# Causal masks by VectorE additions instead of mask products, and the down projection's output scaled by ScalarE and GpSimd

## The edit

The mask products of both kinds are taken out. For the row maxima, a diagonal piece is reduced by one `tensor_tensor_reduce` that adds a wider mask and takes the minimum of the negated sums, writing them back to PSUM. For the transposed scores, VectorE adds the mask to the first 128 queries of both heads in PSUM, and ScalarE's exponential waits for that addition. In the feed-forward block, ScalarE scales the down projection by the row scale, and GpSimd multiplies by the column scale before it adds the residual.

```diff
@@ -584,8 +584,8 @@
     rdenom = sb("rdenom", [P, C])
     attnT = sb("attnT", [P, 2, C])
     go = sb("go", [P, 1])
-    mask_keys = sb("mask_keys", [P, P], BF16)
-    mask_queries = sb("mask_queries", [P, P], BF16)
+    mask_keys = sb("mask_keys", [P, C], BF16)
+    mask_queries = sb("mask_queries", [P, P])
 
     scoresT = [ps(f"scoresT{u}", [P, 2, C]) for u in range(2)]
     outT = ps("outT", [P, C])
@@ -605,6 +605,7 @@
     neg_max_made = sem("neg_max_made")
     max_rows_in = [sem(f"max_rows_in{u}") for u in range(2)]
     scoresT_made = sem("scoresT_made")
+    scoresT_masked = sem("scoresT_masked")
     probs_made = sem("probs_made")
     values_made = sem("values_made")
     probs_added = sem("probs_added")
@@ -623,6 +624,8 @@
     STEPS = [(c, j, max(c * C, j * P), (c + 1) * C - max(c * C, j * P))
              for c in range(NC) for j in range((c + 1) * C // P)]
     NS = len(STEPS)
+    DIAGONAL = [j * P >= c * C for c, j, _, _ in STEPS]
+    ND = sum(DIAGONAL)
 
 
     SCORES = [(h, t, k0, min(C, (t + 1) * P - k0)) for h in range(GH) for t in range(QT)
@@ -815,7 +818,8 @@
             pool.memset(out, value).then_inc(masks_made, 1)
             pool.wait_ge(masks_made, n + 1)
 
-        pool.affine_select(out=mask_keys[:, :], in_=mask_keys[:, :], compare_op=ALU.is_ge,
+        last = mask_keys[:, C - P:C]
+        pool.affine_select(out=last, in_=last, compare_op=ALU.is_ge,
                            fill=MASKED, base=0, pattern=[[-1, P]], channel_multiplier=1
                            ).then_inc(masks_made, 1)
         pool.wait_ge(masks_made, 6)
@@ -899,12 +903,8 @@
                         pe.wait_ge(masks_made, 7)
                     for k in range(3):
                         pe.wait_ge(stack_in[b][k], stacked(i, b, k))
-                diagonal = k0 + nk == (t + 1) * P
                 mm = pe.matmul(bank[:, 0:nk], q_stack[b][0:3 * HD, h, t * P:(t + 1) * P],
-                               k_stack[b][0:3 * HD, h, k0:k0 + nk], start=True, stop=not diagonal)
-                if diagonal:
-                    mm = pe.matmul(bank[:, nk - P:nk], identb[:, :], mask_keys[:, :],
-                                   start=False, stop=True)
+                               k_stack[b][0:3 * HD, h, k0:k0 + nk], start=True, stop=True)
             else:
                 pe.wait_ge(neg_max_made, i * 3 + 3)
                 mm = pe.transpose(bank[0:GH * QT, 0:P], neg_max_parts[:, c, :, :].rearrange("p h t -> p (h t)"),
@@ -958,12 +958,8 @@
                 pe.wait_ge(probs_made, i * 2 * NS + max(2 * s + hp - 1, 0))
             for h2 in range(2):
                 h = hp * 2 + h2
-                diagonal = j * P >= c * C
                 mm = pe.matmul(scoresT[hp][:, h2, 0:nq], k_stack[b][0:3 * HD + 2, h, j * P:(j + 1) * P],
-                               q_stack[b][0:3 * HD + 2, h, q0:q0 + nq], start=True, stop=not diagonal)
-                if diagonal:
-                    mm = pe.matmul(scoresT[hp][:, h2, 0:P], identb[:, :], mask_queries[:, :],
-                                   start=False, stop=True)
+                               q_stack[b][0:3 * HD + 2, h, q0:q0 + nq], start=True, stop=True)
             mm.then_inc(scoresT_made, 1)
 
         turns(pe, prepare, attend_slot, finish, 0)
@@ -1002,7 +998,10 @@
             if s < NS and slot < 2:
                 c, j, q0, nq = STEPS[s]
                 hp = slot
-                act.wait_ge(scoresT_made, i * 2 * NS + 2 * s + hp + 1)
+                if DIAGONAL[s]:
+                    act.wait_ge(scoresT_masked, i * 2 * ND + 2 * sum(DIAGONAL[:s]) + hp + 1)
+                else:
+                    act.wait_ge(scoresT_made, i * 2 * NS + 2 * s + hp + 1)
                 user, ago = slot_user(s)
                 if ago == 0 or later(i, 1):
                     if STEPS[user][1] == 0:
@@ -1059,8 +1058,14 @@
                     if later(i, 1):
                         dve.wait_ge(neg_max_made, i * 3)
                 dve.wait_ge(work_made, n + 1)
-                dve.tensor_reduce(part_max[:, k0 // C, h, t:t + 1], work[u][:, 0:nk], AX_X, ALU.max,
-                                  negate=True).then_inc(work_free[u], 1)
+                if k0 + nk == (t + 1) * P:
+                    dve.tensor_tensor_reduce(
+                        out=work[u][:, 0:nk], in0=work[u][:, 0:nk], in1=mask_keys[:, C - nk:C], scale=-1.0,
+                        scalar=3.0e38, op0=ALU.add, op1=ALU.min,
+                        accum_out=part_max[:, k0 // C, h, t:t + 1]).then_inc(work_free[u], 1)
+                else:
+                    dve.tensor_reduce(part_max[:, k0 // C, h, t:t + 1], work[u][:, 0:nk], AX_X, ALU.max,
+                                      negate=True).then_inc(work_free[u], 1)
                 if c == NSC - 1:
 
                     freed(dve, *(NUMBER[i, ("s", c - k)] for k in range(NB)))
@@ -1090,6 +1095,11 @@
             dve.reciprocal(rdenom[:, cols], rdenom[:, cols]).then_inc(rdenom_made, 1)
 
         def attend_slot(i, b, g, s, slot):
+            if s < NS and slot < 2 and DIAGONAL[s]:
+                dve.wait_ge(scoresT_made, i * 2 * NS + 2 * s + slot + 1)
+                block = scoresT[slot][:, :, 0:P]
+                dve.tensor_tensor(block, block, mask_queries[:, :].unsqueeze(1).to_broadcast([P, 2, P]), ALU.add
+                                  ).then_inc(scoresT_masked, 1)
             if slot in (1, 3):
                 k = (s - DENOM_AT[0] - 1) * 2 + slot // 2
                 if 0 <= k < RQ:
@@ -1187,6 +1197,7 @@
     tT_made = sem("tT_made")
     down_made = sem("down_made")
     y_down_made = sem("y_down_made")
+    y_rescaled = sem("y_rescaled")
     y_made = sem("y_made")
     y_stored = [sem(f"y_stored{u}") for u in range(2)]
 
@@ -1263,7 +1274,10 @@
                 pool.wait_ge(y_down_made, m + 1)
                 if m >= 2:
                     pool.wait_ge(y_stored[m % 2], (m - m % 2) * 8)
-                pool.tensor_tensor(y[:, m % 2, :], y_down[:, m % 2, :], h2[:, m % HR, :], ALU.add
+                pool.tensor_tensor(y[:, m % 2, :], y_down[:, m % 2, :], srow[:, 0:D], ALU.mult
+                                   ).then_inc(y_rescaled, 1)
+                pool.wait_ge(y_rescaled, m + 1)
+                pool.tensor_tensor(y[:, m % 2, :], y[:, m % 2, :], h2[:, m % HR, :], ALU.add
                                    ).then_inc(y_made, 1)
 
     @block.scalar
@@ -1308,6 +1322,12 @@
                                ).then_inc(sq_made, 1)
             if b is not None:
                 silu(b, 0)
+            if c is not None:
+                act.wait_ge(down_made, c + 1)
+                if c >= 2:
+                    act.wait_ge(y_made, c - 1)
+                act.activation(y_down[:, c % 2, :], down[:, :], ACT.Copy, scale=col(t_scale, c)
+                               ).then_inc(y_down_made, 1)
             if x is not None:
                 act.wait_ge(x_turned_made, x + 1)
                 if x >= 2:
@@ -1391,13 +1411,6 @@
                 if a >= R:
                     dve.wait_ge(x_bar_made, a - R + 1)
                 dve.reciprocal(col(x_rstep, a), col(x_step, a)).then_inc(x_rstep_made, 1)
-            if c is not None:
-                dve.wait_ge(down_made, c + 1)
-                if c >= 2:
-                    dve.wait_ge(y_made, c - 1)
-                dve.scalar_tensor_tensor(out=y_down[:, c % 2, :], in0=down[:, :], scalar=col(t_scale, c),
-                                         in1=srow[:, 0:D], op0=ALU.mult, op1=ALU.mult
-                                         ).then_inc(y_down_made, 1)
             if b is not None:
                 for half in range(2):
                     dve.wait_ge(silu_made, 2 * b + half + 1)
```

## The computation

```python
att = jnp.einsum('bhqd,bhkd->bhqk', q, k) / jnp.sqrt(jnp.float32(D))
causal = jnp.tril(jnp.ones((T, T), dtype=bool))
att = jnp.where(causal[None, None], att, -jnp.inf)
att = jax.nn.softmax(att, axis=-1)
out = jnp.einsum('bhqk,bhkd->bhqd', att, v)
...
def _qlinear(qx, scale_x, scale, W, idx, out_idx=None):
    Wr = W[:, idx]
    w_scale = jnp.max(jnp.abs(Wr), axis=1, keepdims=True) / FP8_MAX
    qw = _fp8(Wr / w_scale)
    y = qx * scale_x @ (qw * w_scale).T * scale
...
t = jax.nn.silu(g) * u
qt, st, sct = _reorder_quantize_x(t, down_reorder_index)
y = _qlinear(qt, st, sct, w_down, down_reorder_index)
...
h = h + _L0_ffn_ref(_layernorm(h, axis=-1), ...)
```

## The kernel as it stood

| | |
|---|---|
| time, median of 3 (lowest to highest) | 1003.08 us (1000.48 to 1004.51) |
| the profiled execution: time, span | 1003.2 us, 1001.4 us |
| mean granted TensorE clock, share of full speed | 0.928 |
| busy over the span: TensorE, VectorE, ScalarE, GpSimd | 785.0, 651.1, 410.1, 508.7 us |
| 345 to 425 us (attention): TensorE, VectorE | 74.4, 44.4 us of 80 |
| 790 to 890 us (feed-forward): TensorE, VectorE, ScalarE, GpSimd | 82.7, 94.3, 57.3, 35.5 us of 100 |
| mask products for the row maxima (L906), transposed (L965) | 256 of 244 ns, 256 of 238 ns |
| GpSimd's residual addition (L1266) | 16 of 1773 ns |

### One profiled run, no edit

One profiled execution on the slowest core, in us unless ns is written; L12 is line 12 of the kernel. 1 busy time (PEld: TensorE's weight loads), 2 busy tenths in 40 slices (PEclk: granted clock), 3 DMA queues, 4 the chain that ended last, 5 costly groups with the idle time before them and its releaser, 6 DMA issues. The chain is left out here.

```text
span 1001.4 us, 12087 instructions
## 1 busy us (share of the span) xinstructions
PE 785.0 (78%) x4182; PEld 456.6 (46%) x4197; DVE 651.1 (65%) x1044; ACT 410.1 (41%) x597; POOL 508.7 (51%) x367
## 2 busy tenths in 40 slices
PE   2454455799999899998999989977278878878764
PEld 0222224566465564564645646443134444444431
DVE  3999993371863728538286382741139999999994
ACT  2333332104435244253443534535146555555542
POOL 3978854104756757558465584748412433333311
PEclk9999999759999999999999999989588999999995
DMA  6334451506023060240601405700141112110000
GB/s 191 85 106 138 142 176 56 126 2 158 1 61 89 12 168 2 49 100 12 169 1 37 114 11 142 280 12 11 33 135 42 43 53 59 37 43 22 11 21 32
DMA packets 43823, 74.74 MB, mean 75 GB/s; under 512 B 9453, under 2 KB 20871, under 8 KB 43639
## 3 DMA queue, kind: packets, MB, share of 16 engines
q1 hardware_dynamic: 38375, 59.85, 20.5%
q0 software_dynamic: 5392, 14.16, 5.6%
HBM read 31.63 MB, written 16.92 MB: 48 GB/s over the span
## 5 line engine op out<-in xcount | busy, mean ns | idle before, releaser
L856 POOL TENSOR_TENSOR attn_probs<-attn_probs 128x2048 f32<-128x2048 f32 (+3 forms) x80 | 259.7, 3246 | 119.8 <-PE attn_outT L923 85.1
L1062 DVE TENSOR_REDUCE attn_part_max<-attn_work 128x1 f32<-128x512 f32 (+3 forms) x384 | 191.7, 547 | 96.1 <-PE attn_work L906 76.2
L1013 ACT ACTIVATE attn_probs<-attn_scoresT 128x1024 f32<-128x1024 f32 (+1 forms) x192 | 151.1, 811 | 143.2 <-PE attn_scoresT L965 105.2
L903 PE MATMUL attn_work<-attn_k_stack,attn_q_stack 96*128 96x512 f32 (+3 forms) x384 | 144.4, 437 | 15.4 <-DVE attn_part_max L1062 8.3
L880 PE MATMUL attn_work<-xT,attn_w 128*128 128x512 f32 x576 | 146.0, 407 | 1.3 <-DVE attn_w L1053 1.3
L962 PE MATMUL attn_scoresT<-attn_q_stack,attn_k_stack 98*128 98x512 f32 (+3 forms) x384 | 127.7, 408 | 11.0 <-ACT attn_probs L1013 7.8
L1440 PE MATMUL feed_gu<-xT,feed_xT 128*128 128x352 bf16 x512 | 94.6, 345 | 43.4 <-DVE feed_gu_sb L1337 43.4
L880 PEld LDWEIGHTS attn_work<-xT,attn_w 128*128 128x128 f32 x576 | 109.7, 196 | 31.1 <-issue 9.1
L903 PEld LDWEIGHTS attn_work<-attn_k_stack,attn_q_stack 96*128 96x128 f32 x384 | 76.7, 208 | 75.0 <-issue 38.0
L962 PEld LDWEIGHTS attn_scoresT<-attn_q_stack,attn_k_stack 98*128 98x128 f32 x384 | 74.8, 205 | 34.0 <-ACT attn_probs L1013 17.9
L1440 PEld LDWEIGHTS feed_gu<-xT,feed_xT 128*128 128x128 bf16 x512 | 52.3, 106 | 82.1 <-DVE feed_gu_sb L1337 51.2
(11 more groups left out here) (115 smaller groups left out, 1163.9 us busy)
## 6 DMA issues: line engine op xcount, KB each, us to landing
attn_q_stack<-attn_qk SPq DMA_DIRECT2D x96, 128.0 KB, 2.9
attn_k_stack<-attn_qk POOLq DMA_DIRECT2D x64, 128.0 KB, 4.6
h_scratch<-prep_hid SPq DMA_DIRECT2D x16, 256.0 KB, 2.0
attn_k_stack<-attn_qk SPq DMA_DIRECT2D x32, 128.0 KB, 4.0
attnT_scratch<-attn_attnT SPq DMA_DIRECT2D x16, 256.0 KB, 2.4
feed_attn_in<-attnT_scratch SPq DMA_DIRECT2D x16, 256.0 KB, 2.8
feed_h_in<-h_scratch SPq DMA_DIRECT2D x16, 256.0 KB, 2.7
out_dram<-feed_y SPq DMA_DIRECT2D x16, 256.0 KB, 2.0
```

Source lines behind the costliest of these rows:

```text
L856: pool.tensor_tensor(sums_at(s), sums_at(s), probs[:, PROBS_SLOT[s], :, 0:nq], ALU.add).then_inc(probs_added, 1)
L903: mm = pe.matmul(bank[:, 0:nk], q_stack[b][0:3 * HD, h, t * P:(t + 1) * P], k_stack[b][0:3 * HD, h, k0:k0 + nk], start=True, stop=not diag ...
L1013: act.activation(probs[:, PROBS_SLOT[s], hp * 2:hp * 2 + 2, 0:nq], scoresT[hp][:, :, 0:nq], ACT.Exp, scale=SM_SCALE).then_inc(probs_made, 1)
L1062: dve.tensor_reduce(part_max[:, k0 // C, h, t:t + 1], work[u][:, 0:nk], AX_X, ALU.max, negate=True).then_inc(work_free[u], 1)
```

## Measured

New time over old: 0.9892, so faster.

The changed kernel takes 992.46 us (median, 988.30 to 996.13) against 1003.41 us for the kernel before in the same series: a ratio of 0.9892, 95% interval 0.986 to 0.9923, so 1.1% faster. The prediction was 996 us, with 980 to 1015. The profiled executions took 1003.2 us and 988.3 us, the second the fastest of its seven, so the traces lie 15 us apart and not 11.

What follows compares the result with a forecast made beforehand. The prediction took TensorE and VectorE to pace each other in attention and VectorE, 94% busy, to bound the feed-forward. It summed 1003 + 5 (masks) − 12 (feed-forward) = 996 us, 8 in 10 between 980 and 1015.

Steps and rivals of the forecast that it cites:

- masks +5 us: Attention: moving the masks from TensorE to VectorE comes to about +5 us over eight turns.
- feed-forward −12 us: Feed-forward, VectorE 94% busy: losing its scalings gives about −10 to −12 us; the sum used −12.
- VectorE's 16 removed scalings, 12 us: Feed-forward: VectorE loses 16 scalings of 746 ns, 12 us.
- that is about −10 to −12 us: Feed-forward: net of removed scalings, with ScalarE having room and GpSimd's second pass showing only at the last tile.
- had the room for the moved work: Feed-forward: ScalarE has room for the scalings; GpSimd's second pass, about 1.8 us, shows only at the last tile.
- TensorE's saving counts only as far as VectorE keeps up: Attention, where scores are reduced: TensorE waits for VectorE's score buffers, 22.2 us over 395 us, which limits its saving.
- 1 us lost a turn: Attention, later in a turn: VectorE gains 6 us of work, about what slack and waits hold; 1 us lost.
- put at 83 ns: Attention: each masked reduction needs an accumulator read-out of 83 ns on VectorE, 256 of them, 21 us.
- about 1 us of loss against 1.4 us of gain: First four steps of a turn: 16 masks give 1.4 us, less about 1 us for the first addition behind reciprocals.
- The strongest other side: Attention: VectorE becomes the bound, half its 74 us covered; masks cost 25 us, kernel about 1016 us; slower given 0.30.

## Looking back

### Why the prediction was right in its time and wrong in both of its terms

The time was forecast at 996 us from two terms, masks +5 us and feed-forward −12 us, and measured at 992.5 us. Each term missed by more than the whole gain of 11 us: the kernel before with the feed-forward part of the change alone took 975.65 us, 29 us less, and the masks cost about 17 us (0.0175 of the time, from the ratios with both parts and with the feed-forward part alone). The errors, −17 and +12 us, cancelled for the most part, so the good forecast of the time was luck.

**The main cause of the gain is a collision that the change removes by accident.** The prediction counted the feed-forward part as VectorE's 16 removed scalings, 12 us. In the kernel before, the scaling released GpSimd's residual addition just after VectorE had begun the two multiplications of gate and up, and both engines read two SBUF inputs; the addition was held up behind the first multiplication and the second behind the addition, so that the pair took 2.76 us instead of 1.69 us. With nothing changed but a wait that starts the addition after the multiplications, the kernel took 982.44 us instead of 1004.54 us, 22 us less, although VectorE kept all its work; the removed scaling added only the 7 us from there to 975.65 us. The step that failed is "that is about −10 to −12 us": it took the durations of the rows as fixed and only subtracted the one that was removed. The sign was in the trace before: 704 elements at a mean of 1352 ns, with records from 873 to 1964 ns, where a reduction of 1408 elements took 1620 ns. Of the 22 us (20 us between the two traces), 15.0 us are the multiplications themselves and 4.8 us VectorE's waits for gate and up products that TensorE ran at a lower clock in every second turn.

**ScalarE and GpSimd had the room for the moved work, as forecast.** ScalarE's busy time in the feed-forward block rose from 141 to 151 us of a stretch that became 28 us shorter, and GpSimd's from 79 to 112 us, and VectorE stayed the pace-maker with 206.9 us of 237.5 us.

**The saving of TensorE in the score stretches counted for nothing, nearly as forecast.** The forecast was that TensorE's saving counts only as far as VectorE keeps up, with 1 us lost a turn. A stretch of scores (one turn's row maxima) takes 31.6 us before and 31.6 us after, at full clock. Before:

```profile
314.41:345.99 31.58, 29.67 (x186) 15.83 (x184) 27.00 (x52) 13.18 (x17) 26.13 (x8) 1.00 0.02 9
```

After, in two turns:

```profile
309.91:344.27 34.36, 30.44 (x138) 15.45 (x138) 30.09 (x92) 12.97 (x17) 25.36 (x8) 0.85 0.02 8
446.15:477.72 31.57, 26.87 (x138) 13.62 (x138) 30.00 (x92) 12.97 (x17) 25.37 (x8) 1.00 0.03 10
```

TensorE's busy time (first number after the length) falls by 2.8 us and VectorE's (third) rises by 3.0 us, to 95% of the stretch: the bound moves from the two together to VectorE. The read-out of the masked reduction was put at 83 ns and took 140 ns.

**The masks' cost was mis-sized: +5 us forecast, about 17 us measured.** Three things were left out or too small. At the head of a turn (from the last row maximum to the next turn's first reduction) the first exponential waits 3.8 us in six of the seven, instead of 0.23 us, since its mask addition stands behind four reciprocals; this was foreseen at about 1 us of loss against 1.4 us of gain, so nearly nothing, but four of the seven heads became 1.0 to 2.3 us longer, two kept their length, and only the first became shorter. At the end of a turn the joining of the row maxima (a VectorE operation of 32 columns that puts the partial maxima together) rose from 0.46 to 1.18 us. It ends 0.05 us after GpSimd's last addition of probabilities, which before ran only 0.41 us into it and now 1.13 us:

```profile
414.72 1.26 POOL L860 TENSOR_TENSOR attn_probs<-attn_probs 128x512 f32<-128x512 f32 x1 [1.50 <-ACT attn_probs L1012]
```

```profile
414.85 1.18 DVE L1074 TENSOR_TENSOR attn_neg_max<-attn_part_max 128x32 f32<-128x32 f32 x1
```

The ends of the seven turns are 5.3 us longer in sum, 5.0 us of it in these joinings. And in two turns of the profiled execution the score stretch ran at a granted clock of 0.85 and took 2.8 and 3.6 us longer, where before all seven ran at full clock. In the two traces the seven turns became 15.3 us longer: 4.0 us at the heads, 6.0 us in the score stretches, all of it in those two, and 5.3 us at the ends. With the transposed masks alone moved in the kernel before, it took 1019.24 us instead of 1004.54 us, with the row-maximum masks alone 1009.73 us. The wait of the first exponential is shown, and with the four reciprocals placed behind the first mask addition of the changed kernel it fell to 0.5 us, but the kernel still took 994.65 us, as more score stretches ran at a lower clock in the execution that was profiled. So the split of the 17 us between waits and clock was not settled; that the collision at the turn's end causes its part is read from where the records end, no run removed it.

**The strongest other side**, that the masks cost 25 us and the kernel ends at 1016 us, was half right: the masks did cost most of that, but not because VectorE's work lengthened the score stretches, which kept 31.6 us at full clock, and the feed-forward gave more than twice what stood against it.

### What to carry to other kernels

Before the durations of the rows are summed, compare an engine's record with others of its size. A VectorE instruction with two SBUF inputs whose mean lies far above its shortest record is worth a look at what GpSimd does beside it. Here one wait that shifted GpSimd's addition beside a reduction gave 22 us, and the scaling moved to other engines only another 7 us. A change that shifts when one of these two engines starts can make or remove such a collision, as it did both ways here, so look at what the released engine meets. Taking work off TensorE gave nothing where VectorE was busy for 95% of the stretch, and in some turns the emptier TensorE ran at a lower granted clock.

### What was not expected of the hardware

- VectorE and GpSimd took turns in whole instructions: before the change the first multiplication of gate and up (`feed_t`) took 0.88 us, GpSimd's residual addition behind it 1.85 us, and the second multiplication behind the addition 1.96 us. Beside a reduction of one input the addition took 1.27 us.
- A VectorE operation of 32 columns took 0.19 us with no GpSimd addition beside it and up to 1.25 us with one; in 56 cases out of 56 it ended 46 to 50 ns after the addition.
- The masked reduction is a custom instruction with a read-out of 140 ns behind each, against 83 ns for that of the scaled addition.
- Sixteen products took 2.56 us at a granted clock of 1.00 and 4.13 us at 0.60, after waits of 2.60 and 3.15 us; the wait alone does not tell which, since with the residual addition moved both lengths were seen after 2.08 us.
